# Pair-feature splits two chunks earlier, the last two tiles packed in another buffer by SyncE and GpSimd, and a divided tower

## The diff under test

Four things are changed. (1) `split` of pairs 0 to 5 stands two select chunks before the first `hidden1` part that reads it, not right before it. (2) Tiles 14 and 15 are packed into `packed_last`, which lies in a vector slot that is free by then; SyncE and GpSimd issue six parts each for both tiles, where SyncE had issued all twelve of tile 14, and SyncE, ScalarE and GpSimd four each of tile 15. Each of their three chunks has its own semaphores, its own `last_split` and its own share of the first layer, `last_hidden1`. (3) The tower of pair 6, which stood among the groups of tile 15, has its first two parts before the last group and the rest after the products of tile 15. (4) At the start VectorE builds the first three one-hot chunks before it splits the tables, and TensorE waits for one table's low part at a time. The pitch in `ids_of` is the same number as before for every step.

```diff
 def clump(t, g):
     if t == TILES - 1:
-        before = {1: [("split", i - 1), ("hidden1", i - 1, 0), ("hidden1", i - 1, 1)],
-                  2: [("hidden1", i - 1, 2), ("hidden1", i - 1, 3)]}.get(g, [])
-        after = {0: [("hidden2", i - 2, 1), ("out", i - 2)], 2: [("hidden2", i - 1, 0)],
-                 3: [("hidden2", i - 1, 1), ("out", i - 1)]}.get(g, [])
+        before = {3: [("hidden1", i - 1, 0), ("hidden1", i - 1, 1)]}.get(g, [])
+        after = {0: [("hidden2", i - 2, 1)], 1: [("out", i - 2)], 2: [("split", i - 1)]}.get(g, [])
     elif second and i >= 1:
-        before = {3: [("split", i - 1), ("hidden1", i - 1, 0)]}.get(g, [])
+        before = {3: [("hidden1", i - 1, 0)]}.get(g, [])
 ...
-    out = [("table", k) for k in range(3)] + [("lead",)]
+    out = [("lead",)] + [("table", k) for k in range(3)]
 ...
-        out += weave(chunks_of(i, 0) + chunks_of(i, 1), {4 * g + 4: clump(2 * i - 1, g) for g in range(NGROUPS)})
+        clumps = {4 * g + 4: clump(2 * i - 1, g) for g in range(NGROUPS)}
+        clumps[14] = [("split", i - 2)]
+        out += weave(chunks_of(i, 0) + chunks_of(i, 1), clumps)
 ...
-    out += [("split", PAIRS - 1)]
-    out += [("hidden1", PAIRS - 1, c) for c in range(HC1)] + [("hidden2", PAIRS - 1, c) for c in range(HC2)]
-    return out + [("out", PAIRS - 1)]
+    out += [("hidden1", last - 1, 2), ("hidden1", last - 1, 3), ("hidden2", last - 1, 0), ("last_split", 0)]
+    out += [("hidden2", last - 1, 1), ("last_split", 1), ("out", last - 1), ("last_hidden1", 0), ("last_split", 2)]
+    out += [("last_hidden1", 1), ("last_hidden1", 2)] + [("hidden2", last, c) for c in range(HC2)]
+    return out + [("out", last)]
 ...
+        packed_last = vecs[:, (TILES - 3) % VEC_SLOTS, :, :].rearrange("p b n -> p (b n)")[:, 0:NPAIRCHUNKS * COLS] \
+            .rearrange("p (k b) -> p k b", k=NPAIRCHUNKS)
 ...
             def pack(t):
                 sp.wait_ge(s_g_act, 2 * t + 2)
                 sp.wait_ge(s_g_dve, 2 * t + 2)
+                if t >= TILES - 2:
+                    for n in LAST_BY_SP:
+                        pack_part(sp, t, n).then_inc(s_last[PLACED[n][0]], 16)
+                    return
 ...
-            for n in LAST_BY_POOL:
-                pack_part(pool, TILES - 1, n).then_inc(s_pack_pool, 16)
+            for t in (TILES - 2, TILES - 1):
+                pool.wait_ge(s_g_act, 2 * t + 2)
+                pool.wait_ge(s_g_dve, 2 * t + 2)
+                for n in LAST_BY_POOL:
+                    pack_part(pool, t, n).then_inc(s_last_pool[PLACED[n][0]], 16)
 ...
-                    if i == 0:
-                        pe.wait_ge(s_hi, STEP_AT[q] + len(features))
-                        pe.wait_ge(s_lo, STEP_AT[q] + len(features))
 ...
+                    if i == 0 and c == 0:
+                        pe.wait_ge(s_lo, STEP_AT[q] + j + 1)
 ...
+            def last_hidden1(k):
+
+                pe.wait_ge(s_packed_lo, PAIRS + k)
+                for c in range(HC1):
+                    last = pair_products(mlp_bank(use_of(PAIRS - 1, c)), k, c, False, k == NPAIRCHUNKS - 1)
+                    if k == NPAIRCHUNKS - 1:
+                        last.then_inc(s_mlp, 1)
 ...
+            def last_split(k):
+                for who, done in ((LAST_BY_SP, s_last), (LAST_BY_POOL, s_last_pool)):
+                    count = sum(PLACED[n][0] == k for n in who)
+                    if count:
+                        act.wait_ge(done[k], 2 * 16 * count)
+                if k == 0:
+                    act.wait_ge(s_mlp, use_of(PAIRS - 2, HC1 - 1) + 1)
+                rows = CHUNK_SIZES[k]
+                store(packed_hi[0:rows, k, :], packed_last[0:rows, k, :]).then_inc(s_packed_hi, 1)
```

More of the change, by code:

```diff
@@ L26 @@
 SELECTIONS = [(0, 0), (1, 0), (0, 1), (1, 1), (0, 2), (0, 3), (1, 2), (1, 3)]
-FAST_STEPS = BATCH // COLS * len(STEPS)
 SELECTIONS += [(i, q) for i in range(2, BATCH // COLS) for q in range(len(STEPS))]
@@ L56 @@
 NPAIRCHUNKS = len(CHUNK_SIZES)
-LAST_BY_SP, LAST_BY_ACT, LAST_BY_POOL = (0, 1, 4, 5), (2, 3, 10, 11), (6, 7, 8, 9)
+LAST_BY_SP, LAST_BY_POOL = (0, 1, 4, 5, 6, 7), (2, 3, 8, 9, 10, 11)
 PACK = 16 * len(PLACED)
@@ L149, in plan @@
         out += clump(TILES - 1, g)
-    out += [("dense", PAIRS - 1)] + [step for g in range(NGROUPS) for step in products_of(TILES - 1, g)]
-    out += [("split", PAIRS - 1)]
-    out += [("hidden1", PAIRS - 1, c) for c in range(HC1)] + [("hidden2", PAIRS - 1, c) for c in range(HC2)]
-    return out + [("out", PAIRS - 1)]
+    last = PAIRS - 1
+    out += [("dense", last)] + [step for g in range(NGROUPS) for step in products_of(TILES - 1, g)]
+    out += [("hidden1", last - 1, 2), ("hidden1", last - 1, 3), ("hidden2", last - 1, 0), ("last_split", 0)]
+    out += [("hidden2", last - 1, 1), ("last_split", 1), ("out", last - 1), ("last_hidden1", 0), ("last_split", 2)]
+    out += [("last_hidden1", 1), ("last_hidden1", 2)] + [("hidden2", last, c) for c in range(HC2)]
+    return out + [("out", last)]
 PLAN = plan()
@@ L234, in dlrm_tower @@
         s_pack = [sem(f"s_pack{s}") for s in range(2)]
-        s_pack_act, s_pack_pool = sem("s_pack_act"), sem("s_pack_pool")
+        s_last = [sem(f"s_last{k}") for k in range(NPAIRCHUNKS)]
+        s_last_pool = [sem(f"s_last_pool{k}") for k in range(NPAIRCHUNKS)]
         s_packed_hi, s_packed_lo = sem("s_packed_hi"), sem("s_packed_lo")
@@ L273, in pack_part @@
             s = t % 2
-            return engine.dma_start(packed[row:row + (n1 - n0) * (m1 - m0), k, s * P:(s + 1) * P],
+            to = packed if t < TILES - 2 else packed_last
+            return engine.dma_start(to[row:row + (n1 - n0) * (m1 - m0), k, s * P:(s + 1) * P],
                                     products(t)[n0:n1, m0 - 1:m1 - 1, :])
@@ L280, in ids_of @@
             slot = spread[0:partitions, u % SPREAD_SLOTS, :]
-            pitch = COLS if u < FAST_STEPS else SPREAD_PITCH
+            pitch = COLS
             return slot[:, 0:n * pitch].rearrange("p (n b) -> p n b", n=n)[:, :, 0:COLS]
@@ L303, in pack @@
                 sp.wait_ge(s_g_dve, 2 * t + 2)
+                if t >= TILES - 2:
+                    for n in LAST_BY_SP:
+                        pack_part(sp, t, n).then_inc(s_last[PLACED[n][0]], 16)
+                    return
                 if t >= 2 and t % 2 == 0:
                     sp.wait_ge(s_packed_lo, t // 2)
-                for n in range(len(PLACED)) if t < TILES - 1 else LAST_BY_SP:
+                for n in range(len(PLACED)):
                     pack_part(sp, t, n).then_inc(s_pack[t % 2], 16)
@@ L350, in _ @@
                             .then_inc(s_gath[t % 2][g], 16)
-            pool.wait_ge(s_g_act, 2 * TILES)
-            pool.wait_ge(s_g_dve, 2 * TILES)
-            for n in LAST_BY_POOL:
-                pack_part(pool, TILES - 1, n).then_inc(s_pack_pool, 16)
+            for t in (TILES - 2, TILES - 1):
[3 more added lines that the diff above has]
+                    pack_part(pool, t, n).then_inc(s_last_pool[PLACED[n][0]], 16)
         @block.tensor
@@ L419, in last_dense, with pair_products @@
                     dense_part(unit, c)
+            def pair_products(dst, k, c, start, stop):
+                rows = CHUNK_SIZES[k]
+                for n, (w, x) in enumerate(((w1_hi, packed_hi), (w1_lo, packed_hi), (w1_hi, packed_lo))):
+                    last = nc.tensor.matmul(dst[:, 0:COLS], w[0:rows, k, c * P:(c + 1) * P], x[0:rows, k, :],
+                                            start=start and n == 0, stop=stop and n == 2)
+                return last
             def hidden1_part(unit, c):
                 use = use_of(unit, c)
-                dst = mlp_bank(use)[:, 0:COLS]
                 if c == 0:
@@ L428, in hidden1_part @@
                     pe.wait_ge(s_packed_lo, unit + 1)
-                if 0 < use < LAST_USES:
+                if use > 0:
                     pe.wait_ge(s_m_act, use)
[L431 to L438, removed]
+                for k in range(NPAIRCHUNKS):
+                    pair_products(mlp_bank(use), k, c, k == 0, False)
+                dense_part(unit, c).then_inc(s_mlp, 1)
+            def last_hidden1(k):
[4 more added lines that the diff above has]
+                        last.then_inc(s_mlp, 1)
             def hidden2_part(unit, c):
@@ L476, in _ @@
                     hidden1_part(*step[1:])
+                elif step[0] == "last_hidden1":
+                    last_hidden1(*step[1:])
                 elif step[0] == "hidden2":
@@ L535, in store_products @@
                 last.then_inc(s_g_act, 1)
[L537 to L542, removed]
-            def split(unit):
[L545 to L552, removed]
+            def split(unit):
+                for s in range(2):
+                    act.wait_ge(s_pack[s], PACK * (unit + 1))
                 if unit > 0:
@@ L589, in _ @@
                     split(*step[1:])
+                elif step[0] == "last_split":
+                    last_split(*step[1:])
```

(8 more changed lines are left out.)

## What the kernel has to compute

```python
e = jnp.stack([tbl_0[ids[:, 0]], ..., tbl_25[ids[:, 25]]], axis=1)      # (2048, 26, 128)
all_vecs = jnp.concatenate([dense_proj[:, None, :], e], axis=1)        # 27 vectors
interactions = jnp.einsum('bnd,bmd->bnm', all_vecs, all_vecs)
z = jnp.concatenate([dense_proj, interactions[:, rows, cols]], axis=1) # rows, cols: upper triangle
h = jnp.concatenate([z, dense_proj], axis=1)                           # (2048, 607)
h = jnp.maximum(h @ W_top1 + b_top1, 0.0)                              # 512
h = jnp.maximum(h @ W_top2 + b_top2, 0.0)                              # 256
y = h @ W_top3
```

## Where the time went without the edit

| | |
|---|---|
| median of 3 runs | 420.44 us (419.95 to 421.02) |
| profiled execution, its own time | 418.72 us |
| its span | 416.9 us |
| TensorE busy | 351.0 us (84%) |
| TensorE weight load busy | 319.4 us (77%) |
| VectorE busy | 202.9 us (49%) |
| ScalarE busy | 201.6 us (48%) |
| GpSimd busy | 262.9 us (63%) |
| mean granted TensorE clock | 0.959 |

### Profiler output for the unedited kernel

How to read it: one execution, slowest core, us unless ns; L and a number is a source line. 1 busy time by engine, 2 the same in 40 slices (tenths; PEclk the granted TensorE clock), 3 DMA queues, 4 the chain that set the end, 5 groups by cost and what they waited for, 6 DMA issues and landing times.

```text
span 416.9 us, 13994 instructions
## 1 busy us (share of the span) xinstructions
PE 351.0 (84%) x6208; PEld 319.4 (77%) x6208; DVE 202.9 (49%) x374; ACT 201.6 (48%) x348; POOL 262.9 (63%) x268
## 2 busy tenths in 40 slices
PE   0488999696999988998999998998999899659727
PEld 0487888596989977897979887897889798547526
DVE  1698987256445654554445734556355543111310
ACT  2338545734555555453473554555463366415312
POOL 5777777777777777777777777777777750000020
PEclk9999999989999999998999999999999999859959
DMA  7999533342234333342233323432434220000010
GB/s 201 234 230 307 177 98 105 97 108 77 65 93 108 105 75 100 102 111 65 78 107 88 112 69 96 109 103 68 107 97 114 66 63 6 18 3 2 21 21 1
DMA packets 23556, 39.63 MB, mean 95 GB/s; under 512 B 6374, under 2 KB 14562, under 8 KB 23496
## 3 DMA queue, kind: packets, MB, share of 16 engines
q0 software_dynamic: 8320, 16.82, 15.6%
q1 hardware_dynamic: 10772, 12.19, 11.8%
q10 hardware_dynamic: 4404, 9.74, 7.8%
HBM read 35.61 MB, written 0.01 MB: 85 GB/s over the span
## 4 chain that ended last, share of the span: by engine, by line
PE 71%; DVE 11%; DMA 6%; SPq 4%; ACT 4%; issue 2%; ACTq 1%; another core or an unknown queue 1%; DVEq 0%
PE bank_s L374 34%; PE bank_g L405 10%; PE bank_m L433 8%; PE bank_t L389 6%; PE bank_m L451 5%; DVE onehot L621 4%; SPq L274 4%; PE bank_m L413 3%; DMA products<-in_tbl 2%; DMA spread<-in_ids_select 2%; DVE products L632 2%; DVE packed_lo L640 2%; DVE lo L607 2%; ACT vecs L485 2%; PE bank_s L433 1%
## 5 line engine op out<-in xcount | busy, mean ns | idle before, releaser
L347 POOL DMA_INDIRECT gathered<-in_tbl,ids_all x256 | 259.7, 1014 | 79.8 <-issue 77.1
L374 PE MATMUL bank_s<-onehot,hi 125*128 125x256 f32 x656 | 174.1, 302 | 29.1 <-DVE onehot L621 29.0
L621 DVE TENSOR_SCALAR onehot<-spread,row 125x768 fp32r<-125x768 int32 (+1 forms) x272 | 143.6, 554 | 89.9 <-PE bank_s L374 80.5
L374 PE MATMUL bank_s<-onehot,lo 125*128 125x256 f32 x656 | 164.1, 286 | 0.0
L374 PEld LDWEIGHTS bank_s<-onehot,hi 125*128 125x128 f32 x656 | 127.5, 194 | 36.0 <-issue 18.2
L374 PEld LDWEIGHTS bank_s<-onehot,lo 125*128 125x128 f32 x656 | 127.9, 195 | 0.3
L485 ACT ACTIVATE vecs<-bank_t 128x512 f32<-128x512 f32 x64 | 77.9, 1218 | 42.5 <-PE bank_t L389 40.7
L632 DVE COPY products<-bank_g 26x416 f32<-26x416 f32 x64 | 37.7, 589 | 79.6 <-PE bank_g L405 76.6
L561 ACT ACTIVATE hidden<-bank_m,small 128x256 f32<-128x256 f32 x42 | 19.9, 475 | 85.2 <-PE bank_m L413 72.3
L405 PEld LDWEIGHTS bank_g<-vecs 128*26 128x26 f32 x4096 | 44.7, 104 | 15.4 <-issue 14.0
L405 PE MATMUL bank_g<-vecs 128*26 128x26 f32 x4096 | 53.7, 192 | 2.1 <-issue 1.4
(11 more groups left out here) (42 smaller groups left out, 168.5 us busy)
## 6 DMA issues: line engine op xcount, KB each, us to landing
spread<-in_ids_select ACTq DMA_DIRECT2D x22, 384.0 KB
gathered<-in_tbl,ids_all POOLq DMA_INDIRECT x256
products<-in_tbl SPq DMA_DIRECT2D x9, 448.0 KB
dense<-in_dense_t SPq DMA_DIRECT2D x8, 128.0 KB, 3.8
spread<-in_ids_select ACTq DMA_DIRECT2D x8, 128.0 KB
packed<-products SPq DMA_DIRECT2D x16, 64.0 KB
spread<-in_ids_select SPq DMA_DIRECT2D x2, 384.0 KB
products<-in_w_pairs SPq DMA_DIRECT2D x1, 768.0 KB, 5.1
```

Of the source, the lines that this page charges most:

```text
L347: pool.indirect_dma_start(out=gathered[:, t % 2, SLOT_OF_GROUP[g] + j, :], out_offset=None, in_=tables[f - 1][:, :], in_offset=bass.Indire ...
L374: last = nc.tensor.matmul(dst[:, at:at + COLS], part[0:SEL_P, c * D:(c + 1) * D], onehot[0:SEL_P, number % HOT_SLOTS, j * COLS:(j + 1) * C ...
L621: nc.vector.tensor_scalar(onehot[0:SEL_P, number % HOT_SLOTS, 0:n * COLS].rearrange("p (k b) -> p k b", k=n), ids_of(u, SEL_P), rows[0:SEL ...
```

## Measured

The kernel now needs 4.3% less time.

The changed kernel takes 401.48 us (median of 4 runs, 399.81 to 404.50) beside 420.19 us for the kernel before (median of 4, 417.61 to 421.02). The ratio is 0.9573 with a 95% interval of 0.950 to 0.9645: 18 us faster, give or take 3.

A forecast was written before the change was run, and what follows sets the result against it. The prediction took TensorE as the bound through the select weaves, waiting there for the packed pair's split. Gains of 8 (weaves), 0.8 (start) and 11 us (tail) sum to 19.8, giving 400.5 us, range 394.5 to 407.0.

The forecast's parts named there:

- The weaves: Select weaves: splits two chunks earlier leave some 0.2 us of six waits of about 1.7; 9 us, counted as 8.
- the late packing of the first pair: In the weaves: the first pair's packing lands late, so 8 us are counted in place of 9.
- The start: Kernel start: the 0.54 us one-hot chunk leaves the chain behind the third table, first products begin sooner; 0.8 us gained.
- the dense transfers: At the start: the transfers behind the first products are dense, given with the count of 0.8 us.
- The tail: Kernel end: tile 15's packing lands under pair 6's tower, last first layer ends near 398, not 403.75 to 409.7; 11 us.
- the order of the tower and the shorter queues: Kernel end: two parts precede the last group, half as many packing steps a queue; together 11 us.
- The rival: Over TensorE's 351 us: vanished waits return as lower granted clock, 0.91 for 0.96, ending near 422; slower 0.03.

## Review

### Why the prediction was right

The forecast was 400.5 us, 19.8 us faster, and 401.48 was measured; between the traces the difference is 17.9 us. The main cause is that TensorE had waited for the packed pairs, and no longer does: 8.2 us of six waits inside the weaves (10.4 to 2.2 us) and the 10.1 us wait ahead of the last tower. With the earlier splits alone the kernel took 409.52 us (ratio 0.9714), and with the new tail alone the stage from pair 6's first layer to the end shrank from 48.15 to 38.22 us. The two together make the gain.

That the sum came so close is in part luck. Between the two traces the three terms, forecast as 8, 0.8 and 11 us gained, read 12.2, -3.5 and 9.2, and the errors nearly cancel.

- **The weaves, forecast as 8 us of waits saved.** Right for the waits, 8.2 us. A wait was VectorE's one-hot chunk and three low parts, 1.7 us, standing between TensorE and its next step; two chunks of select work are 1.54 us, and 0.4 us a time is left where 0.2 was reckoned. That remainder, and not the late packing of the first pair for which 9 had been cut to 8, is why it isn't 9. But the stage gained more. In the five traces with the earlier splits the weaves take 287.9 us in the mean (285.6 to 290.1), in the three without them 297.9 (297.5 to 298.2): 10.0 us, of which 8.0 are idle time of TensorE and 2.0 busy time for the same matmuls. The 2.0 I put down to the granted clock, from the records below; that part is argued, not isolated.
- **The start, forecast as 0.8 us gained.** This term had the wrong sign. The work begins 0.65 us earlier and then waits longer for a transfer that lands no sooner. The change reached tile 1 3.5 us later than the kernel before; in the mean of four traces with the new start and four with the old one it is 1.8 us later (61.5 against 59.8). In the times it doesn't show: with the start put back the ratio was 0.9565, with the change 0.9573, and the new start alone was at 0.9978 (0.992 to 1.0035). The step that failed was to let a head start pass through a stretch in which the DMA engines were 95 to 103% busy. The text of the forecast had named the dense transfers and still counted the gain in full.
- **The tail, forecast as 11 us gained.** The traces show 9.2. Pair 6's first layer starts at 360.04 us in place of 368.75, so times of before are 8.7 us ahead of those of after. The packing was timed well: tile 14's was forecast near 379, which is 370.3 after that shift, and SyncE began at 369.85. From pair 6's first layer to the end of pair 7's, the forecast had about 26 us of work and 3 of waits and low clock, 29 in all. The change took 31.82 us, 27.04 busy at a mean granted clock of 0.82 and 4.8 idle; the same code with the start put back took 28.05, 23.80 busy at 0.95. The same work was thus done in 3.2 us less at the higher clock, and the 29 lies between the two. These are the two rows (us from the span's start and length, busy time of TensorE, its weight load, VectorE, ScalarE and GpSimd, granted clock, DMA share, GB/s), the change first:

```profile
360.04:391.86 31.82, 27.04 (x437) 22.77 (x438) 4.81 (x9) 9.03 (x20) 6.91 (x12) 0.82 0.09 14
...
362.40:390.45 28.05, 23.80 (x437) 20.15 (x438) 4.81 (x9) 9.00 (x20) 6.92 (x12) 0.95 0.10 16
```

- **What in the tail gives it.** The forecast gave the order of the tower and the shorter queues one sum. With pair 6's tower put back among the groups the kernel took 409.15 us, and by the stages of the traces the packing alone gives 2.8 us, the order 6.4; by TensorE's idle time and the work moved ahead, which the clock leaves alone, they give 3.8 and 5.7. With all parts issued by SyncE it took 402.24 us, and the stage was 0.3 us longer. So the second queue gives next to nothing here. The work that was moved behind tile 15's products fills the time in which its packing is under way, and the groups that moved ahead of it fill part of the 12 us in which tile 13 is packed (TensorE busy for 6.7 us of them in place of 4.3). Before, ScalarE also issued its four parts of tile 15 only at 396.80 us, when tile 14 had landed (396.77), though the copies had ended at 395.13.
- **The rival, a lower granted clock that takes the gain back.** It didn't come: the mean granted clock went from 0.959 to 0.970. Its price was also a little too high by its own terms: 351 us at 0.91 in place of 0.96 are 19 us more, which ends near 420 and not 422.

### What to carry to other kernels

A wait of an engine is often not the work's length but its place in a neighbour's in-order queue: move the neighbour's step as far ahead as the waiting engine's own work between is long (here 1.7 us of VectorE work, two chunks of 0.77), and check that its input is there by then. At the end of a kernel, keep back work whose input is complete (here one pair's tower) and put it behind the last producer, so that it covers the copies and transfers of the last tile; that was worth some 6 us, and dividing those transfers between two queues 0.3. An earlier start gained nothing here, where the next transfer came through full DMA engines, and it cost a longer idle spell. And before a difference of a few microseconds between two traces is read, split it into idle and busy time: with the same code the busy time of one stage differed by 3 us with the clock, its idle time by 0.5.

### What the runs showed of the hardware

The granted clock fell behind some waits of only 1.7 us. With the tail alone changed (the splits still late) TensorE's stretches around one of them read as follows (TensorE busy first, granted clock behind the five engines):

```profile
284.00:287.00 3.00, 1.28 (x11) 1.08 (x10) 2.67 (x6) 1.03 (x3) 2.33 (x3) 1.00 0.31 87
...
288.00:291.00 3.00, 3.00 (x72) 2.37 (x71) 0.00 (x0) 1.32 (x2) 2.23 (x3) 0.50 0.16 44
```

TensorE waited 1.72 us until 286.85, and the clock was at its lower level, 1.2 in place of 2.4 GHz, from 287.8. Between 102 us and the last select chunk each of the three traces with late splits has six such waits and two such stretches, and all six stretches begin 0.4 to 1.3 us after a wait ended (in the kernel before at 195.3 us after 194.07, and at 331.8 after 331.38). The other twelve waits were followed by none. The five traces with early splits have one stretch among them there. One earlier stretch, beginning between 79 and 101 us, is in all eight traces, so these waits don't explain it. The Trainium skill, in "TensorE: Matmul & The Clock Gate", section "What's actually happening", says that the throttled state is the default and that activity releases it. The trace agrees with both: behind 1.72 us idle the clock was at half, and after a stretch with TensorE fully busy it was back (0.98 from 291 to 295 us). An idle spell can thus be paid for twice, though in these traces only one wait in three was.

The parts of a tile cost SyncE 0.63 to 0.83 us each to issue, and the last landed 1.82 us after its issue: twelve in line made 8.2 us of issue against 1.8 of landing. GpSimd took 0.6 us a part (six in 3.50 us), with a median of 2.1 us from issue to landing for the 8 KB parts of the changed kernel. The Trainium skill, in "DMA: Bandwidth & Descriptors", section "Anatomy of one DMA — SWDGE (gpsimd) path", holds for transfers issued by GpSimd that the fixed cost is mostly completion latency. The trace agrees for one such transfer; for a line of them, on either queue, the issue adds up and the landing doesn't.
